# Attention by pairs of heads in plain fp32, on halves of the TensorE array

### Which function is being tuned?

```python
# 16 sequences, T = 512 tokens, width 128, 16 heads of 64, 32 experts of 64, 8 of them per token
x = x + 0.5 * ffn(layernorm(x))      # shared expert + routed experts, weighted by the gate
# attention
qkv = layernorm(x) @ W_qkv
q, k = rotary(q), rotary(k)
scores = where(causal, q @ k.T / sqrt(64), -1e9)     # per head, 512 x 512
out = softmax(scores) @ v                             # per head, 512 x 64
x = x + concat(out) @ W_out
x = x + 0.5 * ffn(layernorm(x))
```

### What was edited?

The attention now goes by pairs of heads (16 steps instead of 32) and its scores, weighted sums and output projection are plain fp32 matmuls, without split parts. The scores of the even head use rows 0 to 63 of the array and those of the odd head rows 64 to 127, each into its own PSUM bank; their matmuls alternate. The weighted sums of the two heads write rows 0 to 63 and 64 to 127 of one bank from 64 columns of weights each, again alternating. The mask matmul goes ahead of the scores instead of behind them. Four of the six transposed units of a pair are copied back by ScalarE, two by VectorE. The inverses of the row sums are made for each pair, written to DRAM, and read back spread over 64 rows a head; VectorE multiplies by them as it takes the sums out of PSUM. The output projection comes in bursts of four pairs. The query, key and value projections and the feed-forward keep their three split matmuls, q and k are not split any more, and the values have a tile of their own, so fewer feed-forward weights (8 of 17 steps instead of 17) are saved to DRAM and brought back.

```diff
+                def spread_inverse(m):
+
+                    line = inv_dram[m % 2:m % 2 + 1, :]
+                    sp.wait_ge(inv_up, m + 1)
+                    with nc.allow_non_contiguous_dma("one value per row and tile"):
+                        sp.dma_start(line.rearrange("a (c q) -> (a q) c", q=P), inv_sum[m % 2][:]).then_inc(inv_out, 16)
+                    sp.wait_ge(inv_out, 16 * (m + 1))
+                    for e in range(2):
+                        sp.dma_start(inv_bc[m % 2][e * D:(e + 1) * D, :],
+                                     line[:, e * T:(e + 1) * T].broadcast_to([D, T])).then_inc(inv_in, 16)
...
...
+                def scores(m, group):
+                    if group == 0:
+                        pe.wait_ge(rotated_up, 2 * m + 2)
+                    if m == 0 and group < 2:
+                        if group == 0:
+                            pe.wait_ge(silu_done, SEQS * STEPS)
+                        else:
+                            pe.wait_ge(up_used, SEQS * STEPS)
+                    else:
+                        pe.wait_ge(exp_up, exps_done(m, group - 2))
+                    js = S_GROUPS[group]
+                    diagonal, width = S_AT[js[0]] + js[0] * P, P * len(js)
+
+                    for e in range(2):
+                        nc.tensor.matmul(s_bank(m, group, e)[:, diagonal:diagonal + width], ident16[:],
+                                         mask16[:, 0:width], start=True, stop=False, skip_group_check=True)
+
+                    for j in js:
+                        for e in range(2):
+                            rows = slice(D * e, D * e + D)
+                            last = nc.tensor.matmul(s_bank(m, group, e)[:, S_AT[j]:S_AT[j] + (j + 1) * P],
+                                                    qk[0][m % 2][rows, j * P:(j + 1) * P],
+                                                    qk[1][m % 2][rows, 0:(j + 1) * P],
+                                                    start=False, stop=(j == js[-1]), skip_group_check=True)
+                            if j == js[-1]:
+                                last.then_inc(s_ps, 1)
+
+                def transposes(m, i):
+                    e, part = unit(i)
+
+                    pe.wait_ge(exp_up, exps_done(m, 2) - 1 + e)
+                    if i < 2:
+                        if m > 0:
+                            pe.wait_ge(e_dve, (UNITS - ON_ACT) * (m - 1) + i + 1)
+                        elif i == 0:
+                            pe.wait_ge(hidden_up, SEQS * PAIRS)
+                        else:
+                            pe.wait_ge(tile_done, SEQS)
+                    else:
+                        pe.wait_ge(e_act, ON_ACT * m + i - 1)
                     for k in BANKS[part]:
                         for j in range(k, KB):
                             at = T_AT[k] - part * T + (j - k) * P
-                            last = nc.tensor.transpose(t_bank(n, part)[:, at:at + P],
-                                                       e_rows[n % 2][:, P_AT[j] + k * P:P_AT[j] + (k + 1) * P],
+                            last = nc.tensor.transpose(t_banks[e][:, at:at + P],
+                                                       e_rows[m % 2][e][:, P_AT[j] + k * P:P_AT[j] + (k + 1) * P],
                                                        ident[:])
                     last.then_inc(t_ps, 1)
 
-                def attend(n, part):
-                    e, hp = n % 2, n // 2 % HP
-                    pe.wait_ge(t_lo_up, 3 * n + part + 1)
-                    for k in BANKS[part]:
-                        cols = slice(T_AT[k], T_AT[k] + T - k * P)
-
-                        both = v[:, hp // 4, k, hp % 4, 2 * e:2 * e + 2, :].rearrange("p s d -> p (s d)")
-                        nc.tensor.matmul(o_ps[:, k * P:T], both, e_cols[e][0][:, cols],
-                                         start=(k == 0), stop=False, skip_group_check=True)
-                        last = nc.tensor.matmul(o_ps[:, k * P:T], both, e_cols[e][1][:, cols],
-                                                start=False, stop=(k == 2), skip_group_check=True)
-                    if part == 2:
-                        last.then_inc(av_ps, 1)
-
+                def attend(m):
+                    b, hp = divmod(m, HP)
+                    need(pe, o_up, m)
+                    if hp % V_LEAD == 0:
+                        pe.wait_ge(v_up, 8 * b + hp + V_LEAD)
+                    for part in range(3):
+                        if part < 2:
+                            pe.wait_ge(e_act, ON_ACT * m + 2 * part + 2)
+                        else:
+                            pe.wait_ge(e_dve, (UNITS - ON_ACT) * (m + 1))
+                        for k in BANKS[part]:
+                            for e in range(2):
+                                cols = slice(T_AT[k], T_AT[k] + T - k * P)
+                                last = nc.tensor.matmul(o_ps[e * D:(e + 1) * D, k * P:T], v[:, k, 2 * hp + e, :],
+                                                        e_cols[e][:, cols], start=(k == 0), stop=(part == 2),
+                                                        skip_group_check=True)
+                                if part == 2:
+                                    last.then_inc(av_ps, 1)
+
+                def out_burst(q):
+
+                    if q == 0:
+                        pe.wait_ge(w_out_in, 16)
+                    pe.wait_ge(o_up, BURST * (q + 1))
+                    for i in range(BURST):
+                        hp = (BURST * q + i) % HP
+                        last = nc.tensor.matmul(misc_ps[:], w_out[:, hp * P:(hp + 1) * P], o_raw[:, hp, :],
+                                                start=(i == 0), stop=(i == BURST - 1), skip_group_check=True)
+                    last.then_inc(out_mm, 1)
...
+                def head_pair(m):
+                    more, last = m + 1 < HEAD_PAIRS, m == HEAD_PAIRS - 1
+                    if m + 2 < HEAD_PAIRS:
+                        project(2 * (m + 2))
+                    transposes(m, 0)
+                    if more:
+                        scores(m + 1, 0)
+                    if last:
+                        gate_mm(GATES_AHEAD[0])
+                    transposes(m, 1)
+                    in_attention(m)
+                    if m + 2 < HEAD_PAIRS:
+                        project(2 * (m + 2) + 1)
+                    transposes(m, 2)
+                    if more:
+                        scores(m + 1, 1)
+                    if last:
+                        gate_mm(GATES_AHEAD[1])
+                    transposes(m, 3)
+                    if V_LEAD + m < V_CHUNKS:
+                        pe.wait_ge(proj_taken, 2 * (m + 2) + 2)
+                        values(V_LEAD + m, qk_ps)
+                    if m == 9:
+                        var_mm(4)
+                    if last:
+                        up_mm(GATES_AHEAD[0])
+                    transposes(m, 4)
+                    if more:
+                        scores(m + 1, 2)
+                    if last:
+                        up_mm(GATES_AHEAD[1])
+                    transposes(m, 5)
+
+                    if m == 0:
+                        pe.wait_ge(centered, 4)
+                    if m == 1:
+                        pe.wait_ge(var_taken, 4)
+                    if m == 2:
+                        pe.wait_ge(normed, 4)
+                    if m % BURST == 0 and m > 0:
+                        pe.wait_ge(added, m // BURST)
+                    if m == 9:
+                        pe.wait_ge(var_taken, 5)
+                    if m == 10:
+                        pe.wait_ge(normed, 5)
+                    if m == 11:
                         pe.wait_ge(logits_taken, 3)
...
+                    if last:
+                        pe.wait_ge(w_t_up, 3)
+                    attend(m)
...
+                def exps(m, group):
+                    for e in range(2):
+                        act.wait_ge(max_up, 2 * (3 * m + group) + e + 1)
+                        for j in S_GROUPS[group]:
+                            at = e * KB + j
+                            last = nc.scalar.activation(e_rows[m % 2][e][:, P_AT[j]:P_AT[j] + (j + 1) * P],
+                                                        s_bank(m, group, e)[:, S_AT[j]:S_AT[j] + (j + 1) * P], ACT.Exp,
+                                                        bias=neg_max[m % 2][:, at:at + 1],
+                                                        accum_out=row_sum[m % 2][:, at:at + 1])
+                        last.then_inc(exp_up, 1)
+
+                def take_unit(m, i):
+                    e, part = unit(i)
+                    act.wait_ge(t_ps, UNITS * m + i + 1)
+                    if part == 0:
+                        need(act, av_ps, 2 * m)
                     lo, hi = BANK_COLS[part]
-                    copy(e_cols[n % 2][0][:, lo:hi], t_bank(n, part)[:, 0:hi - lo]).then_inc(t_hi_up, 1)
-
-                def v_high(c, blk, half):
```

(134 more changed lines are left out.)

658 lines of the change are left out of this document (166 added, 492 removed), and 4 rows, old and new, of the table PLAN.

### What did one profiled run look like?

How to read it: one execution, slowest core, us unless ns; L and a number is a source line. 1 busy time by engine, 2 the same in 40 slices (tenths; PEclk the granted TensorE clock), 3 DMA queues, 4 the chain that set the end, 5 groups by cost and what they waited for, 6 DMA issues and landing times.

```text
span 456.7 us, 6534 instructions; the slowest of 8 cores (452.3 to 456.7 us)
## 1 busy us (share of the span) xinstructions
PE 423.1 (93%) x2078; PEld 305.1 (67%) x2078; DVE 323.8 (71%) x705; ACT 291.4 (64%) x659; POOL 275.1 (60%) x227
## 2 busy tenths in 40 slices
PE   6896988999889999999999999999998799987997
PEld 3463656777557777777777777777776557765774
DVE  1493788758877767787688877777568974697555
ACT  3442552646547797799878888887888544443543
POOL 1228683568664466778756778877821857552652
PEclk9999897999999999999999999999999999998999
DMA  6911990000000000000000000202150030000000
GB/s 144 315 50 19 370 367 16 2 0 1 0 1 1 2 0 1 0 2 0 2 0 1 1 1 0 71 1 96 79 207 1 1 133 6 0 1 1 24 2 23
DMA packets 4866, 22.21 MB, mean 49 GB/s; under 512 B 1056, under 2 KB 1824, under 8 KB 4064
## 3 DMA queue, kind: packets, MB, share of 16 engines
q1 hardware_dynamic: 4256, 15.11, 10.2%
q0 software_dynamic: 576, 6.68, 4.1%
HBM read 14.58 MB, written 7.21 MB: 48 GB/s over the span
## 4 chain that ended last, share of the span: by engine, by line
PE 60%; DVE 9%; issue 4%; POOL 3%; ACT 2%; DVEq 0%; POOLq 0%; ACTq 0%
PE gate_or_scores L455 9%; PE up_or_transposed L668 7%; PE gate_or_scores L456 5%; PE gate_or_scores L457 5%; PE weights_or_heads L680 4%; PE weights_or_heads L682 4%; PE gate_or_scores L658 3%; PE out_ps L455 2%; PE out_ps L456 2%; PE out_ps L457 2%; PE qk_ps L455 2%; PE weights_or_heads L552 2%; PE qk_ps L457 1%; PE qk_ps L456 1%; PE up_or_transposed L455 1%
## 5 line engine op out<-in xcount | busy, mean ns | idle before, releaser
L1493 DVE TENSOR_REDUCE neg_max<-gate_or_scores 128x1 f32<-128x384 f32 (+1 forms) x127 | 58.7, 484 | 50.1 <-PE gate_or_scores L658 50.0
L967 ACT ACTIVATE stage<-gate_or_scores,neg_max 128x384 f32<-128x384 f32 (+1 forms) x127 | 66.7, 528 | 8.8 <-DVE neg_max L1493 5.7
L1089 POOL TENSOR_TENSOR hidden_lo<-hidden,hidden_hi 128x512 fp32r<-128x512 f32 x35 | 45.3, 1294 | 36.3 <-ACT hidden_hi L906 35.5
L975 ACT CAST e_cols_hi<-up_or_transposed 128x512 fp32r<-128x512 f32 (+1 forms) x96 | 49.3, 516 | 27.3 <-PE up_or_transposed L668 23.4
L1501 DVE TENSOR_TENSOR e_cols_lo<-up_or_transposed,e_cols_hi 128x512 fp32r<-128x512 f32 (+1 forms) x96 | 54.0, 590 | 3.9 <-ACT e_cols_hi L975 3.9
L901 ACT ACTIVATE hidden<-gate_or_scores 128x512 f32<-128x512 f32 x47 | 28.1, 597 | 42.5 <-PE gate_or_scores L457 42.4
L668 PE MATMUL up_or_transposed<-ident,stage 128*128 128x128 f32 x320 | 51.1, 275 | 0.5 <-ACT stage L967 0.5
L455 PE MATMUL gate_or_scores<-k_hi,q_hi 64*128 64x384 f32 (+1 forms) x127 | 48.7, 384 | 0.3 <-ACT stage L967 0.3
L1438 DVE TENSOR_TENSOR hidden<-hidden,up_or_transposed 128x512 f32<-128x512 f32 x47 | 32.0, 683 | 23.2 <-PE up_or_transposed L457 19.8
L680 PE MATMUL weights_or_heads<-e_cols_hi,w 128*128 128x512 f32 (+3 forms) x128 | 45.9, 358 | 1.1 <-ACT o_rest L991 0.7
L1175 POOL TENSOR_TENSOR rotated<-by_cos,swapped 128x512 f32<-128x512 f32 x32 | 42.2, 1319 | 2.5
(11 more groups left out here) (256 smaller groups left out, 1149.7 us busy)
## 6 DMA issues: line engine op xcount, KB each, us to landing
w_split_scratch<-w SPq DMA_DIRECT2D x1, 2304.0 KB, 16.2
w<-w_split_scratch POOLq DMA_DIRECT2D x1, 2304.0 KB, 9.9
stage<-in_w_attn SPq DMA_DIRECT2D x4, 512.0 KB, 8.4
w_split_scratch<-w SPq DMA_DIRECT2D x1, 1920.0 KB, 21.6
w<-w_split_scratch POOLq DMA_DIRECT2D x1, 1920.0 KB, 8.7
stage<-in_w_ffn SPq DMA_DIRECT2D x2, 768.0 KB, 11.3
w_split_scratch<-w SPq DMA_DIRECT2D x1, 1536.0 KB, 24.6
w<-w_split_scratch POOLq DMA_DIRECT2D x1, 1536.0 KB, 7.8
```

The lines of the kernel that those rows point to most:

```text
L967: last = nc.scalar.activation(e_rows[n % 2][:, P_AT[j]:P_AT[j] + (j + 1) * P], s_bank(n, group)[:, S_AT[j]:S_AT[j] + (j + 1) * P], ACT.Exp ...
L975: copy(e_cols[n % 2][0][:, lo:hi], t_bank(n, part)[:, 0:hi - lo]).then_inc(t_hi_up, 1)
L1089: tt(lo[:], hidden_at(k)[:], hi[:].bitcast(F32), ALU.subtract).then_inc(lo_up, 1)
L1493: last = nc.vector.tensor_reduce(neg_max[n % 2][:, j:j + 1], s_bank(n, group)[:, S_AT[j]:S_AT[j] + (j + 1) * P], AX.X, ALU.max, negate=True)
```

### How long did it take before?

| | |
|---|---|
| median of 3 runs | 458.89 us (458.48 to 460.24) |
| the profiled execution | 458.53 us, span 456.7 us |
| PE (matmul) busy | 423.1 us, 93% of the span, 2078 instructions |
| DVE, ACT, POOL busy | 323.8, 291.4, 275.1 us |
| the chain that ended last | PE 60%, DVE 9%, issue 4%, POOL 3%, ACT 2% |

### What was predicted before the run?

The prediction took TensorE to bound the attention stage and summed 458.9 - 28 (matmuls) + 5 - 5 (output projections) + 10 (waiting and edges) = 441 us, range 424 to 472.

### Faster or slower?

The edit cost 38.4% of the run time.

| | time | ratio to the kernel before |
|---|---|---|
| before | 459.25 us (458.48 to 460.24) | |
| after | 636.79 us (631.38 to 638.15) | 1.384 [1.375, 1.393] |

A forecast was written before the change was run, and what follows sets the result against it.

The forecast's parts named there:

- matmuls saved: TensorE in the attention: sums, scores and dropped broadcast matmuls save 1.75 us per pair, 28 us in all.
- output projections moved: Twelve of sixteen output projections now stand in the attention stage, +5 us; four less dear ones behind it, -5 us.
- the chain through maxima and exponentials: ScalarE's chain in the attention, closing once per pair: about 0.5 us waiting each, +8 us, and +2 at the edges.
- The risk named instead: Column halves do not overlap: sums cost 4.4 us instead of 2.35, kernel near 473 us; chance of slower 0.22.
- The weighted sums on two column halves: Attention sums per pair: 2.8 us now, about 2.35 if both halves work at once, a saving of 0.4.
- The scores on two row halves: Attention scores per pair: partial overlap, about 1.5 times one head, 4.2 us with masks, a saving of 1.2.
- The scores before: Split-product scores in the attention of the kernel before, taken as about 5.4 us per pair.
- Output projections behind the attention: Four less dear output projections stay behind the attention stage, -5 us.

### Why was the prediction wrong?

The forecast was 441 us (424 to 472), faster with 0.73; the kernel takes 636.79 us.

**The main cause: the write of the inverses into DRAM in 4-byte pieces holds every pair of heads.** With the same bytes written as 128 rows of 32 bytes, the transfers, the waits and the read back kept (only the order of the values changes, and with it which sum divides which row), the kernel took 418.15 us, 218.6 us less than the change and 41 us less than the kernel before; with the trip left out altogether it took 418.35 us. As changed, the write takes a median of 15.9 us and the read back 5.4 us; with rows of 32 bytes the write lands in 1.4 us.

**The step that failed is a term that was not in the sum.** The forecast listed matmuls saved, output projections moved and the chain through maxima and exponentials, and gave the new trip of the inverses (out to DRAM, back over 64 rows a head) no time and no place. It was in the diff: the taking of a pair's sums waits for it, the sums have one PSUM bank, and the next projection and inverses stand behind it in VectorE's order. So the trip and the 2 us of VectorE's work between two trips set the pace as soon as they are longer than the pair's 11.3 us of TensorE work: the change's trip of 22.5 us gave a loop of 24.5 us, and a trip of 13.6 us, with each partition's values in 64 bytes of its own, gave 15.6. No transfer of the kernel before was cut into single elements, so the 15.9 us could not be read from its trace. But a way to the other side was "the trip is longer than a pair's work", with that work as its bound, and the forecast did not have it. The risk named instead, that halves of the array do not work together, did not come.

**Why the trip was so long.** It is not the path: rows of 32 bytes over the same path cost nothing. It is not a price per element: with 128 elements of 4 bytes instead of 1024 from the third pair on the kernel still took 595.41 us. With 1024 elements, each partition's in 64 bytes of its own, it took 488.77 us. The Trainium skill (DMA: Bandwidth & Descriptors, Specifications) states that below 512 bytes the DMA engines read, modify and write. The runs agree that small writes can be dear, but rows of 32 bytes are below that too and landed in 1.4 us; the measurement decides. What the runs order by is the number of separate writes into the same short stretch: 16 gave a median write of 13.5 to 16.8 us, 8 gave 8.0, 2 gave 1.4. That this number is the cause is argued and not shown, since the partitions that write and the size of a write changed along with it.

**And why it counted in full.** VectorE makes the inverses of pair m only after it has taken the sums of pair m-1, so each trip starts when the one before has ended. With the reciprocal moved ahead of that, and nothing else changed, the kernel took 554.99 us, 82 us less, and the median loop of a pair was 19.6 us instead of 24.5.

**The lower clock is a consequence.** While TensorE waited, its granted clock was a mix of the two levels, 1.2 and 2.4 GHz, a mean of 0.66 to 0.80 of full speed in stretches of 50 us, and it stayed at 0.81 behind the attention. With 32-byte rows, where TensorE hardly waited, it was 1.00 through most of the attention and behind it. By the traces, the kernel after differs from the one with 32-byte rows by 199.5 us between the first and the last weighted sum (146.4 to 521.8 us against 147.0 to 322.9) and by 21 us from there to the end (114.5 against 93.5 us). Of these 21 us some 12 are still the trip: VectorE takes the last pair's sums at 534.0 us, 12 us after they are done, against 0.4 us after them with 32-byte rows. The other 9 us (102.3 against 93.1 us behind that point) are where the work is the same and the mean clock was 0.81 and 1.00. Windows of the kernel after, and of the one with 32-byte rows:

```profile
300.00:350.00 50.00, 28.87 (x136) 16.61 (x135) 15.57 (x37) 13.65 (x41) 10.16 (x8) 0.73 0.06 11
...
550.00:600.00 50.00, 48.59 (x187) 36.24 (x186) 32.53 (x79) 20.34 (x38) 26.36 (x23) 0.81 0.02 6
```

```profile
200.00:240.00 40.00, 40.00 (x245) 24.33 (x245) 27.68 (x66) 25.35 (x77) 19.17 (x15) 1.00 0.10 28
320.00:400.00 80.00, 75.38 (x328) 52.91 (x327) 49.61 (x106) 35.17 (x64) 39.43 (x33) 1.00 0.01 5
```

**The other terms, against the kernel with 32-byte rows (418.15 us where 441 was forecast).**
- The weighted sums on two column halves: 2.35 us a pair forecast, 2.30 measured. The size is right, and column halves work together as the forecast assumed.
- The scores on two row halves: 4.2 us a pair with masks forecast, from partial overlap; measured 1.17 + 0.95 + 1.07 = 3.2. This term was too dear by 1.0 us a pair, 16 us. Half of that is the overlap: the scores alone take 2.75 us for two heads where 1.5 times one head, 3.2 us, was forecast and one head alone would need 2.15. The other half is the masks, 0.44 us where the forecast's 4.2 leaves 1.0. The Trainium skill (TensorE: Matmul & The Clock Gate, Part 3, The mechanism) states that matmuls on different tiles of the array run at once and start about 4 ns apart; the trace agrees, the records of the two heads start in pairs, 6 to 7 ns apart where they alternate.
- The scores before were under-priced too. The forecast had 5.4 us a pair with masks. The chain of waits before has 1.05, 0.88 and 1.05 us for the three groups of one head, 6.0 us a pair, so the saving was 2.8 us a pair and not 1.2. The last two groups of a head, L658 the mask:

```profile
150.04 0.37 PE gate_or_scores L455
150.41 0.17 PE gate_or_scores L456
150.58 0.18 PE gate_or_scores L457
150.76 0.16 PE gate_or_scores L658
...
152.42 0.31 PE gate_or_scores L455
...
153.26 0.22 PE gate_or_scores L658
153.47 0.22 PE up_or_transposed L668 x2
```

- Waiting of 0.5 us a pair, 8 us, for the chain through the maxima: TensorE was busy for 40.0 of 40 us in the middle of the attention and idle for 4.8 of its 175.9 us in all, 3.9 of them in one wait for a copy on VectorE near the end. Before it was idle for 1.7 of 208.2 us.
- Output projections behind the attention: 5 us less forecast. The second feed-forward as a whole is 11 us shorter, 104.6 us before (352.1 to 456.7) and 93.5 now, which was not taken apart.
- Between the first and the last weighted sum it is 208.2 us before and 175.9 us: 32 us less.

### What carries over to other kernels?

Where a buffer or an engine's order waits for a new transfer once per step, that transfer is a term of the sum. Compare its time with the step's work before counting the matmuls. Here a small result written as one contiguous run per partition landed in 1.4 us, and as single values that interleave partitions in some 16. So try the contiguous form first. What reads the values back must be able to use their order, and a kernel that does was not built here. If a long trip can't be avoided, start it as soon as its input is there, ahead of waits for the trip before.

### What did the runs show of the hardware?

- Writes of 4 bytes from 16 partitions into each 64 bytes took a median of 13.5 to 16.8 us whether 128, 512 or 1024 were written, 128 rows of 32 bytes 1.4 us.
- The length of a DMA's packets in the trace does not show this cost. In the write issued at 262.91 us all packets of the 1024 elements had begun by 264.50 us, and each took some 7 ns. The semaphore's 16 increments came from 278.17 to 280.65 us, all of them late and not one alone.
- Such a write can be reported after some 8 us, and the read of the same stretch is then long. With all the elements, 9% of the writes ended within 10 us, and the reads behind them took a median of 15.3 us, against 5.0 us behind writes of 12 us and more. In the kernels whose 16 partitions write into the same 64 bytes, write and read together had medians of 20.0 to 25.5 us.
- With both heads' reads from one 2 KB region instead of two, the kernel took 682.11 us against 630.31 with the same number of elements; the median write was 16.8 against 15.1 us and the read 7.4 against 5.7. Why was not tried further.
- Plain fp32 matmuls with 64 rows or 64 columns in the two halves of the array run together: 2.30 us for the sums of two heads against 2.15 us worked out for one. They did so too where two matmuls of one head stood together (2.36 us).
- Each score group on row halves had a price of its own beside its columns, in the kernel with 32-byte rows: it took 0.20 us over one head's columns, and the four transposes behind it 0.59 us instead of 0.44. By these rows that is an estimate of 0.35 us for each of the three score groups of a pair. That the change from the whole array to halves is the cause was not tried.
